# Context turned by VectorE instead of TensorE, and the ends of the program reordered, in an eight-core attention and mixture layer kernel

**Trace summary.** One profiled execution on the slowest core, in us unless ns is written; L12 is line 12 of the kernel. 1 busy time (PEld: TensorE's weight loads), 2 busy tenths in 40 slices (PEclk: granted clock), 3 DMA queues, 4 the chain that ended last, 5 costly groups with the idle time before them and its releaser, 6 DMA issues.

```text
span 227.9 us, 4017 instructions; the slowest of 8 cores (224.7 to 227.9 us)
## 1 busy us (share of the span) xinstructions
PE 214.8 (94%) x1366; PEld 155.6 (68%) x1374; DVE 159.3 (70%) x482; ACT 140.7 (62%) x299; POOL 71.2 (31%) x88
## 2 busy tenths in 40 slices
PE   6399989999999999999999999999999999799993
PEld 5389777866676755658559668998785665455881
DVE  2278983999979899679643735777879997234552
ACT  2461688479757496698754792397386769575140
POOL 4813607217244200078142422162320006112020
PEclk9769988999999999999999999999999999999999
DMA  4896002000500010022241000000000000100011
GB/s 96 285 295 145 0 6 91 7 1 0 190 7 3 0 51 23 0 72 69 74 140 68 28 0 3 0 0 3 2 1 3 3 1 0 50 0 1 3 40 52
DMA packets 7252, 10.32 MB, mean 45 GB/s; under 512 B 2144, under 2 KB 3760, under 8 KB 7232
## 3 DMA queue, kind: packets, MB, share of 16 engines
q1 hardware_dynamic: 7232, 10.06, 14.8%
HBM read 8.91 MB, written 0.52 MB: 41 GB/s over the span
## 4 chain that ended last, share of the span: by engine, by line
PE 82%; DVE 7%; DMA 4%; ACT 3%; issue 1%; SPq 1%; POOL 0%; DVEq 0%; ACTq 0%
PE scores L896 13%; PE work L795 12%; PE ctx_ps L915 11%; PE work L865 10%; PE work L812 9%; PE work L814 9%; PE work L818 9%; DVE work L1110 3%; PE scores L901 3%; DMA stage<-in_w 3%; PE scores L922 2%; DMA QT<-minus_max 2%; PE work L997 1%; PE work L998 1%; ACT QT L609 1%
## 5 line engine op out<-in xcount | busy, mean ns | idle before, releaser
L687 ACT ACTIVATE probs<-scores 128x512 f32<-128x512 f32 (+1 forms) x128 | 66.3, 570 | 24.9 <-PE scores L896 12.8
L896 PE MATMUL scores<-QT,KT 128*128 128x512 f32 (+1 forms) x128 | 46.7, 433 | 1.2 <-DMA QT<-minus_max 1.2
L865 PE MATMUL work<-KT,QT 128*128 128x384 f32 (+11 forms) x144 | 42.2, 379 | 0.9 <-ACT KT L666 0.7
L1110 DVE CUSTOM_DVE_ANT_0 work<-work,seen_sb 128x288 f32<-128x288 f32 (+7 forms) x64 | 34.7, 607 | 2.9 <-PE work L865 2.6
L865 PEld LDWEIGHTS work<-KT,QT 128*128 128x128 f32 x144 | 25.4, 190 | 8.4 <-DVE rowmax L1110 2.1
L915 PE MATMUL ctx_ps<-probs,V 128*32 128x512 f32 (+1 forms) x256 | 29.9, 573 | 0.0
L896 PEld LDWEIGHTS scores<-QT,KT 128*128 128x128 f32 x128 | 23.8, 192 | 7.0 <-DMA QT<-minus_max 2.1
L525 POOL TENSOR_TENSOR rstd<-veps,neghalf 128x1 f32<-128x1 f32 x14 | 7.8, 559 | 65.5 <-DVE veps L1035 65.5
L544 POOL TENSOR_TENSOR rot<-qk,sin_sb 128x160 f32<-128x160 f32 (+1 forms) x24 | 13.8, 594 | 34.5 <-DVE qk L1056 25.5
L1114 DVE TENSOR_REDUCE rowmax<-work 128x2 f32<-128x128 f32 (+7 forms) x48 | 19.9, 462 | 2.7 <-PE work L874 2.4
L812 PE MATMUL work<-w_hi,xT_hi 128*128 128x384 f32 (+1 forms) x64 | 20.8, 341 | 0.3 <-ACT xT_hi L623 0.2
(11 more groups left out here) (124 smaller groups left out, 438.8 us busy)
## 6 DMA issues: line engine op xcount, KB each, us to landing
stage<-in_w SPq DMA_DIRECT2D x6, 384.0 KB, 3.3
stage<-in_wd SPq DMA_DIRECT2D x4, 512.0 KB, 4.5
stage<-in_wf SPq DMA_DIRECT2D x2, 536.0 KB, 4.3
x_sb<-in_x SPq DMA_DIRECT2D x4, 256.0 KB, 5.7
probs<-in_w SPq DMA_DIRECT2D x2, 384.0 KB, 8.9
x_own<-x_sb SPq DMA_DIRECT2D x4, 128.0 KB, 2.9
out_x<-x_own SPq DMA_DIRECT2D x2, 256.0 KB, 2.0
b_sb<-in_b SPq DMA_DIRECT2D x1, 384.0 KB, 8.1
```

The source lines that it names most:

```text
L687: nc.scalar.activation(probs[:, s % RING, lo:hi], scores[:, s % SCORE_BANKS, lo:hi], ACT.Exp).then_inc(exp_done, 1)
L865: ins = nc.tensor.matmul(bank(unit)[:, 0:len(gs) * keys], QT[:, n % QRING, q, j * P:(j + 1) * P], KT[:, layer, gs[0]:gs[-1] + 1, 0:keys], ...
L896: ins = nc.tensor.matmul(scores[:, s % SCORE_BANKS, lo:hi], KT[:, layer, g, i * P:(i + 1) * P], QT[:, n % QRING, g // 2, lo:hi], start=Tru ...
L1110: drained(nc.vector.tensor_tensor_reduce(bank(unit)[:, 0:keys], bank(unit)[:, 0:keys], seen[:, BANK - keys:BANK], 1.0, MASKED, ALU.add, AL ...
```

**Starting point.**

| | before |
|---|---|
| time, median of 2 runs (us) | 228.26 (227.69 to 228.83) |
| the profiled execution: its time, span of its slowest core | 229.92, 227.9 |
| span of the other cores | 224.7 to 226.4 |
| TensorE busy | 214.8 us, 94% |
| VectorE busy | 159.3 us, 70% |
| ScalarE busy | 140.7 us, 62% |
| GpSimd busy | 71.2 us, 31% |

**Task.**

```python
x = x + attn_a(layernorm(x))   # rotary, 32 heads of 16 in 8 groups, causal, dense w_dense + bias
x = x + ffn(layernorm(x))      # W_base + bias, and a rank-16 part mixed by a softmax over 8 experts
x = x + attn_b(layernorm(x))   # rotary, 32 heads over 8 key heads, causal, Wo
x = x + ffn(layernorm(x))
# attention: softmax(q k^T * scale, masked) v -> ctx (tokens x 512) -> ctx @ W^T
```

**Modification.**

- The steps CT and cT leave TensorE. normalise now turns the context from PSUM by a VectorE transpose of 32x32 blocks (so the copy of drain_ctx goes), divides, and turns back by a second VectorE transpose; the dense weights' rows are permuted on the host to match (context_rows).
- The low part of the turned context is subtracted by GpSimd, but for the last half.
- The maxima are transposed as 128x80 in place of 128x16.
- b1 is loaded in halves, x tile 2 earlier; the warm-up matmuls are 15 at the start (10 before) and 7 ahead of the first QKV product (8 ahead of the second xT before); the 8 ahead of the first natural scores go.
- In the last tile the O product, residual, statistics, application of the norm and the stores go in two halves.
- All step lists are spelled anew; many waits are now written out where an order was implied before.

```diff
-WARM_START, WARM_SECOND, WARM_MAXIMA = 10, 8, 2
+WARM_START, WARM_SECOND = 15, 7
+MAXIMA, PIECE, LAST, LAST_HALF, TAIL_CUT = 80, 512, TILES - 1, [TILES - 1, 1], HID // 2
...
-            def drain_ctx(n, hf):
...
-                nc.vector.tensor_copy(ctxT[:, hf, :].rearrange("p (h j q) -> p j h q", h=QPG, j=JPT),
-                                      ctx_ps[:].rearrange("p (j h q) -> p j h q", j=JPT, h=QPG)).then_inc(ctx_ready, 1)
             def normalise(n, hf):
...
+                dve.wait_ge(pv_done, BLOCKS.index((n, hf, key_tiles(n) - 1)) + 1)
+                turned = nc.vector.transpose(ctxT[:], ctx_ps[:])
+                turned.then_inc(ctx_ready, 1)
+                src = ctxT[:].rearrange("p (b v) -> p b v", v=VW)
+                inverse = rsum[:, hf, :]
+                dve.wait_ge(ctx_ready, half_index(n, hf) + 1)
+                wait_mark(mark(nc.vector.reciprocal(inverse, src[:, :, HD])))
+                wait_mark(mark(nc.vector.tensor_tensor(ctxn[:].rearrange("p (b d) -> p b d", d=HD), src[:, :, 0:HD],
+                                                       inverse.unsqueeze(2).to_broadcast([P, QPG * JPT, HD]), ALU.mult)))
                 if n:
+                    dve.wait_ge(turned_hi, TURNED.index(("cT", n - 1, hf)) + 1)
+                    dve.wait_ge(ctx_low, half_index(n - 1, hf) + 1)
+                nc.vector.transpose(ctx_turned[:, hf].rearrange("p h (j q) -> p j h q", q=QB), ctxn[:]
+                                    ).then_inc(ctx_normalised, 1)
...
+            def context_low(step):                                   # GpSimd
+                hi, lo = split_turned(step)
+                pool.wait_ge(turned_hi, TURNED.index(step) + 1)
+                nc.gpsimd.tensor_tensor(lo, turned_bank(step), hi.bitcast(F32), ALU.subtract).then_inc(ctx_low, 1)
...
             for step in ORDER["tensor"]:
                 if kind == "xT":
-                    if at[0] == 1:
-                        keep_warm(WARM_SECOND, *zeros)
...
                 elif kind == "QKV":
+                    if at == [0, 0]:
+                        keep_warm(WARM_SECOND, *zeros)
...
-                    if at[:2] == [0, 0]:
-                        keep_warm(WARM_MAXIMA, sel_sb[:], sel_sb[:].unsqueeze(1).to_broadcast([P, BANK // P, P]))
...
-                elif kind == "CT":
-                    turn(step, columns(ctxT[:, hf, :]))
-                elif kind == "cT":
-                    turn(step, columns(ctxn[:])[context_pieces(at[1])], [("CT", *at)])
                 elif kind == "O":
...
+                    halves = [("O", n, 0, HID)]
+                    if n == LAST:
+                        halves = [("O", n, 0, TAIL_CUT), ("right", n, TAIL_CUT, TAIL_CUT)]
...
+            def last_residual():
+                for unit, first in ((("O", LAST), 0), (("right", LAST), TAIL_CUT)):
+                    drained(nc.vector.tensor_tensor(rows[:, cut], bank(unit)[:, 0:TAIL_CUT], rows[:, cut], ALU.add), unit)
+                    if first == 0:
+                        nc.vector.bn_stats(last_stats[:, 0, :], rows[:, cut])
```

More of the change, by code:

```diff
@@ L68 @@
 SCORE_BANKS, WORK_BANKS = 3, 4
-WARM_START, WARM_SECOND, WARM_MAXIMA = 10, 8, 2
+WARM_START, WARM_SECOND = 15, 7
 QRING = 2
+MAXIMA = 80
+PIECE = 512
+LAST = TILES - 1
+FIRST_WIDE = 2
+LAST_HALF = [LAST, 1]
+TAIL_CUT = HID // 2
 ROPE_BASES = (1000000.0, 10000.0)
@@ L174, in steps_by_kind @@
         found[kind] = [(kind, n) for n in range(TILES)]
-    for kind in ("QKV", "add", "split", "QT", "MT", "ctx", "CT", "cT", "O"):
+    for kind in ("QKV", "add", "split", "QT", "MT", "ctx", "cT", "O"):
         found[kind] = [(kind, n, hf) for n in range(TILES) for hf in (0, 1)]
@@ L204, in takes_part @@
         return own_tile(at[0])
+    if kind == "cT" and engine in ("vector", "gpsimd"):
+        return (engine == "vector") == (at == LAST_HALF)
     if kind == "O" and engine == "vector":
@@ L356, in program @@
         ident_loaded, tables_loaded, masks_loaded = sem("ident_loaded"), sem("tables_loaded"), sem("masks_loaded")
-        b1_loaded, bd_loaded, bf_loaded, lora_loaded = sem("b1_loaded"), sem("bd_loaded"), sem("bf_loaded"), sem("lora_loaded")
+        b1_loaded = [sem(f"b1_loaded{hf}") for hf in (0, 1)]
+        bd_loaded, bf_loaded, lora_loaded = sem("bd_loaded"), sem("bf_loaded"), sem("lora_loaded")
         chunk_loaded = [sem(f"chunk_loaded{i}") for i in range(len(CHUNKS))]
@@ L416, in turned_bank @@
         def turned_bank(step):
-            pieces = KT_HID // 2 if step[0] == "cT" else KT_HID
-            return bank(step)[:, 0:pieces * P].rearrange("p (k c) -> p k c", k=pieces)
+            if step[0] == "cT":
+                return ctx_turned[:, step[2]]
+            return bank(step).rearrange("p (k c) -> p k c", k=KT_HID)
         def split_turned(step):
@@ L530, in add_bias @@
                 pool.wait_ge(xn_ready[norm], n + 1)
-                nc.gpsimd.tensor_tensor(rows_of(n), rows_of(n), bias, ALU.add).then_inc(bias_added[norm], 1)
+                if (norm, n) == (1, LAST):
+                    pool.wait_ge(xn_right, 1)
+                for c in range(0, HID, PIECE):
+                    ins = nc.gpsimd.tensor_tensor(rows_of(n)[:, c:c + PIECE], rows_of(n)[:, c:c + PIECE], bias[:, c:c + PIECE], ALU.add)
+                ins.then_inc(bias_added[norm], 1)
             def sine(n, hf):
@@ L616, in norm_apply, with readers_before @@
                     wait_filled(act, work_filled, last)
-                nc.scalar.activation(xn[:, norm % 2, count % 2, :], rows, ACT.Identity, bias=offset[:, norm, count:count + 1],
+                width = TAIL_CUT if (norm, count) == (1, LAST) else HID
+                nc.scalar.activation(xn[:, norm % 2, count % 2, 0:width], rows[:, 0:width], ACT.Identity, bias=offset[:, norm, count:count + 1],
                                      scale=rstd[:, norm, count:count + 1]).then_inc(xn_ready[norm], 1)
-            def turn_hi(step):
-                wait_filled(act, work_filled, step)
+            def readers_before(step):
+                kind, n = step
+                if kind == "xP":
+                    return [("QKV", n + 2, 1)] if n < 2 else [("KV", n - 2), ("QKV", NT, 1)]
+                if n < 2:
+                    return []
+                return [("QKV", n - 2, 1)] if kind == "xT" else [("F", n - 2)]
+            def turn_hi(step):
+                if step[0] == "cT":
+                    _, n, hf = step
+                    act.wait_ge(ctx_normalised, half_index(n, hf) + 1)
+                    if n and hf == 0:
+                        act.wait_ge(ctx_taken, n)
+                    elif n:
+                        wait_filled(act, work_filled, ("O", n - 1))
+                else:
+                    wait_filled(act, work_filled, step)
+                    for reader in readers_before(step):
+                        wait_filled(act, work_filled, reader)
                 nc.scalar.activation(split_turned(step)[0], turned_bank(step), ACT.Copy).then_inc(turned_hi, 1)
@@ L785, in wait_turned, with wait_low @@
                     turned_seen[0] = count
+            def wait_low(source):
+                if source == ("cT", *LAST_HALF):
+                    pe.wait_ge(last_low, 1)
+                elif source[0] == "cT":
+                    pe.wait_ge(ctx_low, half_index(*source[1:]) + 1)
+                else:
+                    wait_read(source)
             def close_unit(ins, unit):
@@ L880, in turn_max @@
                 open_unit(("MT", n, hf), last[-WORK_BANKS:])
-                close_unit(nc.tensor.transpose(bank(("MT", n, hf))[0:NJ, 0:P],
-                                               rowmax[:, hf].rearrange("p e r j -> p (e r j)"), ident_sb[:]), ("MT", n, hf))
+                close_unit(nc.tensor.transpose(bank(("MT", n, hf))[0:MAXIMA, 0:P], rowmax[:, hf, :], ident_sb[:]), ("MT", n, hf))
             def score(n, hf, i, c):
@@ L974, in _ @@
                         pe.wait_ge(weights_split, chunks_of("wd2" if own_tile(n) else "wd1"))
-                    product(("O", n), (cT_hi, cT_lo), slice(0, P), (wd_hi, wd_lo), 0, HID, ("cT", n, hf), context_pieces(hf),
-                            opens=(hf == 0), closes=(hf == 1))
+                    halves = [("O", n, 0, HID)]
+                    if n == LAST:
+                        halves = [("O", n, 0, TAIL_CUT), ("right", n, TAIL_CUT, TAIL_CUT)]
+                    for kind, n, first, width in halves:
+                        ins = product((kind, n), (cT_hi, cT_lo), slice(0, P), (wd_hi, wd_lo), first, width, ("cT", n, hf),
+                                      context_pieces(hf), opens=(hf == 0), closes=(hf == 1))
+                    if hf == 0:
+                        ins.then_inc(ctx_taken, 1)
                 elif kind == "fT":
                     pe.wait_ge(xn_ready[1], at[0] + 1)
+                    if at[0] == LAST:
+                        pe.wait_ge(xn_right, 1)
                     turn(step, columns(xn[:, 1, at[0] % 2, :]))
@@ L996, in _ @@
```

(57 more changed lines are left out.)

126 lines of the change are left out of this document (82 added, 44 removed), and 6 rows, old and new, of the table TAKE_PART.

**Effect.** Run time went up by 1.3%.

The kernel after takes 231.49 us (median of 11 runs, 229.58 to 247.48) against 227.95 us before (10 runs on the same chip, 227.43 to 229.37): 1.0132 times the time before, 95% interval 1.0096 to 1.0167. It is slower by 3.5 us where 9 us less were forecast. The profiled execution took 231.21 us. Single long runs such as the 247.48 do not enter the ratio.

A forecast was written before the change was run, and what follows sets the result against it. TensorE was taken to bound the kernel between its two ends; 7.3 us (middle), 2.5 (start) and 3 (end) sum to 12.8, less 3.5 given back, for 219.0 us, range 214.5 to 224.0.

The forecast's parts named there:

- Work taken from TensorE comes off the time, as far as no other engine takes the path over: Between the kernel's two ends: the chain of waits runs almost wholly over TensorE's matmuls, so less TensorE work means less time.
- the 7.3 us for 66 transposes: Middle: context transposes removed from TensorE, without the six of the last half, save 0.11 us each, 7.3 us.
- Its load stays about level: VectorE: copy, reciprocal and product stay, one transpose comes and one subtraction goes, so its load hardly changes.
- The give-back of 3.5 us: Deducted from 12.8 us: VectorE nearly full from 60 to 90 us, low part behind GpSimd's weight subtractions, many added waits.
- The start, 2.5 us: Start: seven warm-up matmuls at a faster clock, and the eight ahead of the natural scores dropped, save about 2.5 us.
- The tail, 3 us: From last context to residual 5.6 us becomes about 3.9; halves of residual, statistics, norm and store hide 1.3; together 3.
- The strongest way to the other side: VectorE transpose from PSUM takes twice the copy's 0.70 us: VectorE gets 8 us more, PV waits, time 230 us.
- The chance of 0.03 for slower: Whole kernel: chance 0.03 of slower, beside 0.85 for faster by over 2% and 0.12 for within 2%.

**Why the prediction was wrong.**

The prediction was 219.0 us, and the kernel took 231.49: 1.3% slower than before (227.95), where 4% faster was forecast. The main cause of the slowdown is one that the prediction did not name: GpSimd's long operations, no longer than before but in new places, hold VectorE's operations that have both inputs in SBUF, and TensorE waits behind them. A rotary product usually of 0.49 us took 2.15 beside a weight subtraction of 2.42, and the next took 1.50 beside a bias addition of 1.55; such stalls sum to 5.8 us on core 6 and 7.1 on core 0 after, and to 0.8 before (worked out from the timelines as length above the form's usual). With only GpSimd's operations cut in pieces the kernel took 226.96 us, 4.5 less and a little below before (0.9946, 0.9902 to 0.9991). The same cut in the kernel before cost 2 us, so the gain comes from the stalls.

That is 4.5 us of the 12.5 by which the forecast was missed. With the pieces the kernel is still 8 us above 219.0. In those 8 stand the cost of the VectorE transposes, shown below, and a lower clock: from 25 to 40 us it was 1.00 on seven of eight cores before, and 0.66 or 0.77 after, with the pieces as without. Over the whole run the two dies lost 1.6 and 1.9 points of mean clock. By two cores of one run (221.8 us at a mean of 1.000, 224.4 at 0.975) that is worth some 2 us, an estimate. What lowers the clock there stays open.

The steps, one by one:

- **"Work taken from TensorE comes off the time, as far as no other engine takes the path over"**, and with it the 7.3 us for 66 transposes: this is the step that failed. The work did go: no transpose of the context is left on TensorE. But it did not come off the time. With the VectorE transposes alone, in the order of before and at a clock of 0.988 to 0.999, the kernel took 232.94 us, 1.0211 of before: 4.8 us slower, where the 72 transposes at 0.11 us would give 7.9. So TensorE came to wait, or its matmuls to stand further apart, by some 12.7 us (an estimate, by that difference). The prediction took a chain that runs over TensorE to mean that the other engines had room, and VectorE was busy 27.45 of 30 us in the middle. With the two transposes it took a larger part of the path (chain: DVE 23%, before 7%): transpose, reciprocal, division and transpose, 1.8 us in a row, now stand ahead of the row maxima that free TensorE's banks. That this order is what costs is argued from the timeline. What was tested is the load: with part of VectorE's two new operations left out the same kernel took 230.45 us, 2.5 less, and a like cut in the kernel before brought nothing (228.68).
- **"Its load stays about level"**: VectorE's busy time rose from 159.3 to 166.2 us. The count of steps was right and the prices too: the transpose from PSUM took 0.71 us against the copy's 0.69, the second one 0.45 against the subtraction's 0.42. Some 5 of the 6.9 us are stalls (5.8 less 0.8). The division and the context's low part also changed kind, from one operand in PSUM to both in SBUF, which the diff showed.
- **The give-back of 3.5 us**, for VectorE's limit, GpSimd's queue and added waits: this term was too small. VectorE's limit was seen, and sized at a gain of at most 2.5 us in 30; with the transposes alone the whole term was lost. The queue on GpSimd was looked for in the wrong place. Among TensorE's longer waits none is for the low part moved there; it was VectorE that waited for GpSimd.
- **The start, 2.5 us**: the seven warm-up matmuls took 1.86 us in place of 3.76 for eight, and the first QKV product began at 10.4 us in place of 14.4, so at that point more was gained than forecast. By the maxima's first transpose this was spent: 31.2 us after, 30.5 before. Putting the eight other warm-up matmuls back changed the time by 0.9 us, not clear of the noise. A weight chunk that ScalarE took too early, and waited 1.95 us for, may be one place where it went; with that step later the kernel took 229.44 us, 2.0 less.
- **The tail, 3 us**: from the start of the last context's way out of PSUM to the end it was 19.1 us before and 18.65 after, so 0.5 us came of it. The halves and the dropped transposes did shorten the dense product: its first half reached the residual 3.6 us behind that start, where the whole took 5.6 before. But u, the softmax-weighted product of the FFN, took 1.43 us in place of 0.35 beside a bias addition, the same mechanism again (timelines below).
- **The strongest way to the other side**, a VectorE transpose at twice the copy's price and 230 us: the time was near that by luck, for another reason. The price is 0.71 us. The chance of 0.03 for slower was too small for a plan whose largest term rested on one engine's chain with another more than 90% busy beside it.

The stall in the tail, by the timelines of VectorE and GpSimd in the kernel after. u is held although its start is put 0.02 us ahead of the addition's:

```profile
217.71 1.43 DVE L1332 SCALAR_TENSOR_TENSOR u<-e,erec,f 128x128 f32<-128x128 f32 x1
```

```profile
217.73 1.26 POOL L566 TENSOR_TENSOR x_own<-x_own,bf_sb 128x512 f32<-128x512 f32 x1 [0.96 <-ACT xn L663]
```

The same two before, where the addition starts only after u has ended:

```profile
217.29 0.35 DVE L1183 SCALAR_TENSOR_TENSOR u<-e,erec,f 128x128 f32<-128x128 f32 x1
```

```profile
218.04 1.27 POOL L531 TENSOR_TENSOR x_own<-x_own,bf_sb 128x512 f32<-128x512 f32 x1 [1.17 <-ACT xn L617]
```

What stays open: with GpSimd's operations in pieces, the eight warm-up matmuls back and the weight chunk later, all at once, the kernel took 227.06 us, which is not the sum of the three gains. Of the 4.8 us that the VectorE transposes alone cost in the old order, 2.3 are not divided between load, order and stalls. The kernel after with the pieces is 6 us faster than those transposes alone in the old order, so the new step lists and the change's other parts do repair much of what the transposes cost; no run had them without the transposes.

**What to carry to other kernels.**

Before long GpSimd operations are moved, or VectorE's are moved to stand beside them, list which of VectorE's run at the same time: those with both inputs in SBUF can stand still until GpSimd's operation ends (0.49 us became 2.15 here), those that read PSUM did not. The mean of one form in the groups by form, against its shortest, shows such stalls at a glance (492 to 700 ns here), and an edit that takes an operand out of PSUM puts an operation on that list. A TensorE share of 94% does not price work taken from it while the engine that drains its banks is above 90% busy in the same stretch: 72 transposes moved to VectorE, with little else changed, made this kernel 4.8 us slower.

**What the runs showed of the hardware.**

- VectorE turns 32x32 blocks of a 128x512 float32 tile from PSUM in 0.71 us, at the price of a copy (0.69), and 128x256 within SBUF in 0.45.
- The transpose of the maxima itself takes the same with 80 stationary columns as with 16 (means of 290 and 286 ns), and its weight load 0.12 us in place of 0.09. Other steps stand ahead of it in the two kernels, and no run changed the width alone, so what the width is worth on the chain is not shown.
- Pieces have a price: two weight subtractions of the kernel before take 4.78 us whole and 5.62 in eight pieces. The pieces made the kernel before 2 us slower (1.0082) and the kernel after 4.5 us faster.
- Equal waits of TensorE did not cost equal clock: all eight cores waited 1.9 us at the same step (near 57 us), and from 58 to 65 us three were then granted 0.76 and five 1.00.
